# Edge and node setup of a four-layer graph network in one block, with degrees counted by two digits of the row

### What does this kernel compute?

```python
src, dst = src[_o], dst[_o]            # _o = argsort(dst, stable)
deg = jnp.maximum(jax.ops.segment_sum(jnp.ones(dst.shape, jnp.float32), dst, num_segments=6250), 1.0)
h = jnp.maximum(_layernorm(x, axis=-1), 0.0)
x = x + _L0_gnn_ref(h, node_vec1, deg[:, None], edge_attr_4, edge_attr_10, ..., src, dst)
h = jnp.maximum(_layernorm(x, axis=-1), 0.0)
x = x + _L1_gnn_ref(h, ..., src, dst)
h = jnp.maximum(_layernorm(x, axis=-1), 0.0)
x = x + _L2_gnn_ref(h, src, dst, edge_weight, ...)
h = jnp.maximum(_layernorm(x, axis=-1), 0.0)
x = x + _L3_gnn_ref(h, edge_index, ...)
# in layer 0: deg_isqrt = 1 / sqrt(deg); f = fctp(h, W_li) * deg_isqrt; m = fctp(h, W_lm)
```

### Which lines change?

All setup blocks become one block. The tile firsts are read from the input dst, ahead of the pad copies. The gathers go by kind (seven for dst, seven for src, seven for weights), and the attribute buffers are doubled. The row of an edge is split into a high digit of 32 values and a low digit of 4; for four steps at a time TensorE multiplies the one-hots of the two digits (128 columns by 16), ScalarE copies out the blocks that belong to one step, and at the end eight fp32 multiplications by the one-hot of the node tile sum them into the degrees. The load of x starts once the weight gathers have landed, and its statistics run in the same block. The row arithmetic of the records keeps its form. Left out below: declarations, the moved loads of weights and node attributes, the transposes into lanes, the records, and the closing arithmetic.

```diff
@@ -870,335 +870,390 @@
...
-            sp.wait_ge(s_pad, 160)
-            with nc.allow_non_contiguous_dma(reason="one dst of each edge tile"):
-                sp.dma_start(frow_i[0:1, :], dst_pad.rearrange("(a t p) -> a t p", a=1, p=P)[:, :, 0]).then_inc(s_first, 16)
...
-                pool.indirect_dma_start(gdst[:, b, :], None, rows(dst_pad), at).then_inc(s_gd, 16)
-                pool.indirect_dma_start(gsrc[:, b, :], None, rows(src_pad), at).then_inc(s_gs, 16)
-                pool.indirect_dma_start(gw[:, b, :], None, rows(w_pad), at).then_inc(s_gw, 16)
...
-                    pool.wait_ge(s_tr, 3 * KB + 4 * b)
-                pool.indirect_dma_start(g4[:, :], None, rows(a4_pad), bass.IndirectOffsetOnAxis(ap=tki[:, b:b + 1], axis=0)).then_inc(s_g4, 16)
-                if b:
-                    pool.wait_ge(s_p10, b)
-                pool.indirect_dma_start(g10[:, :], None, rows(a10_pad), bass.IndirectOffsetOnAxis(ap=tki[:, b:b + 1], axis=0)).then_inc(s_g10, 16)
...
-            dve.wait_ge(s_ndr, 48)
-            dve.wait_ge(s_cp, 3 * KB)
-            with dve.Fori(0, K // 8) as i:
-                for h in range(2):
-                    dve.wait_ge(s_cn, 2 * i + h + 1)
-                    nc.vector.tensor_tensor(oh4[:, h, :, :], iota[:, :].unsqueeze(1).broadcast_to([P, 4, P]),
-                                            relS[:, ds(8 * i + 4 * h, 4)].unsqueeze(2).broadcast_to([P, 4, P]), ALU.is_equal)
-                    nc.vector.tensor_tensor(nh4[:, h, :, :], iota[:, 0:NT].unsqueeze(1).broadcast_to([P, 4, NT]),
-                                            nodeF[:, ds(8 * i + 4 * h, 4)].unsqueeze(2).broadcast_to([P, 4, NT]),
-                                            ALU.is_equal).then_inc(s_oh, 1)
...
-    with Stage() as sk:
...
-    load_nodes(x_sb, a["x"], N)
-    layernorm_stats(x_sb, rstd, shift)
...
+        FT, HC, HI, LO = E // P, P // 2, 32, 4
+        NG = KP // LO // 2
...
+                with nc.allow_non_contiguous_dma(reason="one dst of each edge tile"):
+                    sp.dma_start(first[0:1, 0:FT], a["dst"][0:FT * P].rearrange("(a t p) -> a t p", a=1, p=P)[:, :, 0]).then_inc(s_first, 16)
+                    sp.dma_start(first[0:1, FT:ET], a["dst"][FT * P:FT * P + 1].rearrange("(a t) -> a t", a=1)).then_inc(s_first, 16)
...
+                sp.wait_ge(s_gw, 16 * KB)
+                sp.dma_start(x_sb[:, 0:FULL, :], a["x"][0:FULL * P, :].rearrange("(t p) c -> p t c", p=P)).then_inc(s_x, 16)
...
+                pool.wait_ge(s_tk, 1)
+                pool.wait_ge(s_pad, 160)
+                for to, of, s in ((gdst, dst_pad, s_gd), (gsrc, src_pad, s_gs), (gw, w_pad, s_gw)):
+                    for b in range(KB):
+                        pool.indirect_dma_start(to[:, b, :], None, rows_of(of),
+                                                bass.IndirectOffsetOnAxis(ap=tki[:, b:b + 1], axis=0)).then_inc(s, 16)
+                for b in range(KB):
+                    if b > 1:
+                        pool.wait_ge(s_tr, 3 * KB + 4 * (b - 1))
+                    pool.indirect_dma_start(g4[b % 2][:, :], None, rows_of(a4_pad),
+                                            bass.IndirectOffsetOnAxis(ap=tki[:, b:b + 1], axis=0)).then_inc(s_g4[b % 2], 16)
+                    if b > 1:
+                        pool.wait_ge(s_p10, b - 1)
+                    pool.indirect_dma_start(g10[b % 2][:, :], None, rows_of(a10_pad),
+                                            bass.IndirectOffsetOnAxis(ap=tki[:, b:b + 1], axis=0)).then_inc(s_g10[b % 2], 16)
...
+                link(nc.vector.tensor_copy(gdst[:, :, :], three(relS)))
+                link(nc.vector.tensor_scalar(gdst[:, :, :], gdst[:, :, :], 2, None, ALU.arith_shift_right))
+                link(nc.vector.tensor_copy(hiF, gdst[:, :, :]))
+                link(nc.vector.scalar_tensor_tensor(loF, hiF, -float(LO), three(relS), ALU.mult, ALU.add))
+
+                def one_hots(b):
+                    for z in range(2):
+                        freed(dve, s_ch, 2 * b + z - 1)
+                        at = slice(HC * z, HC * z + HC)
+                        nc.vector.tensor_tensor(hiO[z][:, :, :], iota[:, 0:HI].unsqueeze(1).broadcast_to([P, HC, HI]),
+                                                hiF[:, b, at].unsqueeze(2).broadcast_to([P, HC, HI]), ALU.is_equal)
+                        nc.vector.tensor_tensor(loO[z][:, :, :], iota[:, 0:LO].unsqueeze(1).broadcast_to([P, HC, LO]),
+                                                loF[:, b, at].unsqueeze(2).broadcast_to([P, HC, LO]), ALU.is_equal).then_inc(s_oh, 1)
...
+                for n in range(NT // 2):
+                    if n == 0:
+                        dve.wait_ge(s_x, 32)
+                    for j in range(2):
+                        ins = nc.vector.bn_stats(bn[:, 2 * n + j, :], x_sb[:, 2 * n + j, :])
+                ins.then_inc(s_bn, 1)
+                dve.wait_ge(s_pc, 1)
+                nc.vector.tensor_copy(cnt[:, :], pC[:, :]).then_inc(s_deg, 1)
...
+                def chunk(b):
+                    freed(pe, s_ev, 4 * (b - 1))
+                    for z in range(2):
+                        pe.wait_ge(s_oh, 2 * b + z + 1)
+                        for g in range(HC // LO):
+                            at = (z * HC // LO + g) * LO * LO
+                            ins = nc.tensor.matmul(pB[b % 2][:, at:at + LO * LO],
+                                                   hiO[z][:, LO * g:LO * g + LO, :].rearrange("p s i -> p (s i)"),
+                                                   loO[z][:, LO * g:LO * g + LO, :].rearrange("p s i -> p (s i)"), start=True, stop=True)
+                        ins.then_inc(s_ch, 1)
...
+                for b in range(KB):
+                    pe.wait_ge(s_rel, b + 1)
+                    turn(relK[:, b, :])
+                chunk(0)
+                pe.wait_ge(s_src, 1)
+                for b in range(KB):
+                    turn(gsf[:, b, :])
+                chunk(1)
+                pe.wait_ge(s_gw, 16 * KB)
+                for b in range(KB):
+                    turn(gw[:, b, :])
+                for b in range(KB):
+                    pe.wait_ge(s_g4[b % 2], 16 * (b // 2) + 16)
+                    for c in range(4):
+                        turn(g4[b % 2][:, :].rearrange("k (e c) -> k c e", c=4)[:, c, :])
+                    if b + 2 < KB:
+                        chunk(b + 2)
...
+                            for s in range(LO):
+                                ins = nc.tensor.matmul(pC[:, :], lanes[:, h, s, :, :].rearrange("g i l -> g (i l)"), nhG[:, h, s, :],
+                                                       start=(h == 0 and s == 0), stop=(h == 1 and s == LO - 1))
+                        ins.then_inc(s_pc, 1)
...
+                def evacuate(b):
+                    act.wait_ge(s_ch, 2 * b + 2)
+                    for s in range(LO):
+                        at = slice(HI * s, HI * s + HI)
+                        nc.scalar.activation(digits[at, :, b * HI:(b + 1) * HI],
+                                             pB[b % 2][at, :].rearrange("p (g t l) -> p t l g", t=LO, l=LO)[:, s, :, :], ACT.Copy).then_inc(s_ev, 1)
...
```

More of the change, by code:

```diff
@@ L872, in build @@
             a4S = st0.sb("a4S", [P, 4, KP])
[L873 to L933, removed]
-                        sp.wait_ge(s_pad, 160)
-                        with nc.allow_non_contiguous_dma(reason="one dst of each edge tile"):
-                            sp.dma_start(frow_i[0:1, :], dst_pad.rearrange("(a t p) -> a t p", a=1, p=P)[:, :, 0]).then_inc(s_first, 16)
[L938 to L973, removed]
-                        pool.wait_ge(s_const, 4)
-                        pool.affine_select(out=ident[:, :], in_=ident[:, :], compare_op=ALU.not_equal, fill=1.0, base=0,
-                                           pattern=[[-1, P]], channel_multiplier=1).then_inc(s_const, 1)
-                        pool.wait_ge(s_tk, 1)
-                        for b in range(KB):
-                            at = bass.IndirectOffsetOnAxis(ap=tki[:, b:b + 1], axis=0)
-                            rows = lambda t: t.rearrange("(t q) -> t q", t=ET)
-                            pool.indirect_dma_start(gdst[:, b, :], None, rows(dst_pad), at).then_inc(s_gd, 16)
-                            pool.indirect_dma_start(gsrc[:, b, :], None, rows(src_pad), at).then_inc(s_gs, 16)
-                            pool.indirect_dma_start(gw[:, b, :], None, rows(w_pad), at).then_inc(s_gw, 16)
-                        for b in range(KB):
-                            if b:
-                                pool.wait_ge(s_tr, 3 * KB + 4 * b)
-                            pool.indirect_dma_start(g4[:, :], None, rows(a4_pad), bass.IndirectOffsetOnAxis(ap=tki[:, b:b + 1], axis=0)).then_inc(s_g4, 16)
-                            if b:
-                                pool.wait_ge(s_p10, b)
```

(185 more changed lines are left out.)

278 lines of the change are left out of this document (277 added, 1 removed).

### Where does the old version spend its time?

One profiled execution on the slowest core, in us unless ns is written; L12 is line 12 of the kernel. 1 busy time (PEld: TensorE's weight loads), 2 busy tenths in 40 slices (PEclk: granted clock), 3 DMA queues, 4 the chain that ended last, 5 costly groups with the idle time before them and its releaser, 6 DMA issues. The chain is left out here.

```text
span 6762.9 us, 85388 instructions
## 1 busy us (share of the span) xinstructions
PE 5162.5 (76%) x20275; PEld 3360.5 (50%) x20275; DVE 4920.5 (73%) x10938; ACT 2092.7 (31%) x5847; POOL 3683.6 (54%) x4676
## 2 busy tenths in 40 slices
PE   1358999999995788888847877776857777777576
PEld 1244444444454666666634433333445555655366
DVE  3947999999984577777775555555558788887765
ACT  1026888888872211111121000000211111111233
POOL 2004555555530588888806777776068777775010
PEclk7578999999998787778777667776967878778788
DMA  4032222322224444444423333332144333332201
GB/s 125 0 115 81 85 85 85 85 85 85 85 72 120 113 111 111 110 110 110 111 76 103 103 104 103 103 104 85 40 137 110 102 102 103 102 104 70 80 10 39
DMA packets 332330, 619.02 MB, mean 92 GB/s; under 512 B 94543, under 2 KB 207469, under 8 KB 331519
## 3 DMA queue, kind: packets, MB, share of 16 engines
q0 software_dynamic: 171200, 474.81, 25.6%
q1 hardware_dynamic: 153546, 133.33, 6.5%
q10 hardware_dynamic: 7200, 6.56, 0.3%
HBM read 554.07 MB, written 67.57 MB: 92 GB/s over the span
## 5 line engine op out<-in xcount | busy, mean ns | idle before, releaser
L290 POOL DMA_INDIRECT G<-table,ib x1760 | 1713.2, 973 | 412.3 <-issue 410.8
L1268 POOL DMA_INDIRECT G<-table,srcI x880 | 832.0, 945 | 1001.2 <-ACT zt L1292 595.7
L548 PE MATMUL pM<-G,one 128*128 128x260 f32 (+1 forms) x3520 | 1102.9, 444 | 231.4 <-DVE G L413 165.5
L423 DVE TENSOR_TENSOR acc<-acc,pM 128x260 f32 (+1 forms) x1760 | 758.3, 431 | 352.5 <-PE pM L548 213.8
L655 PE MATMUL pM<-G,one 128*128 128x256 f32 x1760 | 811.3, 567 | 253.2 <-issue 144.8
L193 POOL DMA_INDIRECT G<-table,ib x880 | 840.9, 956 | 234.9 <-issue 234.9
L1392 PE MATMUL pM<-zt,one 128*128 128x512 f32 x1760 | 935.3, 612 | 3.7 <-DVE zt L1340 2.1
L548 PEld LDWEIGHTS pM<-G,one 128*128 128x128 f32 x3520 | 664.7, 211 | 536.8 <-DVE acc L423 254.6
L1292 ACT ACTIVATE zt<-G,a4S 128x128 f32<-128x128 f32 x2640 | 856.5, 389 | 0.0
L655 PEld LDWEIGHTS pM<-G,one 128*128 128x128 f32 x1760 | 379.3, 259 | 671.5 <-DVE one L628 478.5
L635 DVE TENSOR_TENSOR acc<-acc,pM 128x256 f32 x880 | 370.3, 421 | 413.2 <-PE pM L655 408.4
(11 more groups left out here) (304 smaller groups left out, 7158.9 us busy)
## 6 DMA issues: line engine op xcount, KB each, us to landing
G<-table,ib POOLq DMA_INDIRECT x2640, 2.8
far<-step_rec SPq DMA_DIRECT2D x224, 64.0 KB
G<-table,srcI POOLq DMA_INDIRECT x880, 2.8
table<-row SPq DMA_DIRECT2D x100, 128.0 KB, 1.7
table<-row SPq DMA_DIRECT2D x50, 132.0 KB, 1.7
table<-row SPq DMA_DIRECT2D x50, 130.0 KB
base<-aux SPq DMA_DIRECT2D x50, 128.0 KB, 1.8
bs<-base SPq DMA_DIRECT2D x50, 128.0 KB, 2.7
```

The source lines that it names most:

```text
L290: pool.indirect_dma_start(G[:, par * C + j, 0:ROW], None, tab, bass.IndirectOffsetOnAxis(ap=ib[:, par * C + j:par * C + j + 1], axis=0)).t ...
L423: nc.vector.tensor_tensor(to, to, pM[j % R][:, :], ALU.add).then_inc(s_acc, 1)
L548: nc.tensor.matmul(pM[j % R][:, :], one[:, par * C + j, :], G[:, par * C + j, :], start=True, stop=True).then_inc(s_m, 1)
L1268: pool.indirect_dma_start(G[:, k % GS, :], None, table[0], bass.IndirectOffsetOnAxis(ap=srcI[:, k:k + 1], axis=0)).then_inc(s_g[k % GS], 16)
```

### How long did it take before?

| | |
|---|---|
| kernel, median of 3 runs | 6765.8 us (6765.04 to 6768.19) |
| profiled execution's own time, and its span | 6765.0 us, 6762.9 us |
| mean granted TensorE clock | 0.81 |
| busy over the span | PE 5162.5 us (76%), DVE 4920.5 us (73%), POOL 3683.6 us (54%), ACT 2092.7 us (31%) |

### Faster or slower?

The kernel now needs 4.2% less time.

The changed kernel takes 6484.6 us (6482.58 to 6488.04, 4 runs) beside 6767.0 us of the kernel before in the same session: a ratio of 0.958 (95% interval 0.957 to 0.960), 282 us less. The weights of the first node stage are read at 147.3 us of the span; before it was 421.57 us.

The account below looks back on a forecast made before the run. A serial setup was taken to bound the kernel; its new steps summed to the first node-stage weights being read near 150 us instead of 421.57, saving 272 us: 6765.8 - 272 = 6494 us, range 6470 to 6520.

Parts of the forecast that it names:

- The serial setup: Everything before the first node stage's weights are read, at 421.57 us; claimed to bound the kernel, with nothing behind it touched.
- The tile firsts: Early setup: no longer waiting for the pads (36.39 us before), they should land near 7 us.
- the search: Setup, behind the tile firsts: 24 us long before, to end near 31 us; gathers still wait for pads, about 33 us.
- The dst gathers: Setup, behind the pads: 21 gathers at 1.25 us each last to about 60 us, with dst there at 46 us.
- The old one-hots: VectorE's one-hots for the degrees in the old setup, behind the attribute loop: 228 us, 178 columns a step.
- The new ones: One-hots of 36 columns a step: 14 halves, 38 us in all, from about 52 us on, beside the gathers.
- The doubled attribute rounds: Seven setup rounds, 8.7 us each before; bounded by traffic with x, 17 MB from 60 us, ending near 120 us.
- Statistics: Statistics of x in the setup, 18.6 us long before, to end at about 120 us, with the rounds.
- lanes and sums: Setup step behind the attribute rounds and statistics, forming the degrees: 5 us.
- closing rows: Arithmetic for the rows of the records, behind lanes and sums: 14 us.
- store: Store of the records at the setup's end: 9 us, then a barrier and the weights read near 150 us.
- The rival: Long stages: TensorE granted about 5% less, giving back some 260 us, ending at 6755 to 6790 us; no separate chance given.

### Why was the prediction right?

The change saved 282 us where 272 were forecast. The main cause is the form of the counting: VectorE's one-hots shrank from 178 columns a step (128 for the row, 50 for the node tile) to 36 (32 for the high digit, 4 for the low one), by the timeline from 193.5 us to 36.6. With the old one-hots alone put back into the new block the kernel took 6649.3 us instead of 6484.6, and the setup, up to the read of the first weights, 307.8 us instead of 147.3: 160.5 of the 274.2 us that the setup gained. (6.7 us of the 160.5 are a pause in which the old one-hots waited, by way of TensorE, for a late gather.) The other 113.7 us are gained with the old one-hots as well, by the one block and its new order.

Three parts of that rest were measured by putting each back alone. Counting behind the gathers instead of beside them makes the setup 46.2 us longer, x loaded behind the attribute rounds 25.1 us, the tile firsts read behind the pads 22.4 us. They need not add up to the 113.7 us, since each was undone in the presence of the others and of the new one-hots; what the absent barriers, the doubled buffers and the records beside the rest give was not taken apart.

Point by point:

- The serial setup bounds the kernel there, and nothing behind it changes. Right: 274.2 of the 280.5 us of span are the setup. The part behind it took 6335.1 us against 6341.3, and 6327.9 to 6339.7 us in five variants of the changed kernel, each with one thing put back or left out ahead of it.
- The tile firsts were to land near 7 us and the search to end near 31. They were in use at 5.77 and the tile numbers stood at 27.0; the gathers then waited for the pads until 35.49, 2.5 us later than forecast.
- The dst gathers were to be there at 46 us and the one-hots to start near 52. The data came at 51.96, 6 us late, of which 2.5 us are the later pads and the rest the landing behind the seventh issue. Then 9.4 us of VectorE's arithmetic on rows and digits lie ahead of the one-hots, where 6 had been allowed, and they started at 61.35. It cost little: with no counting at all the setup is only 9.2 us shorter, because the rounds beside it end only 1.4 us earlier without it.
- The old one-hots were put at 228 us of the setup. That is the sum of their durations; neighbours overlap, and by the timeline they took 193.5 us. This is the term that was mis-sized most, and it did no harm, since the forecast built the new setup up from its own parts and did not subtract the old one-hots. The new ones were sized at 38 us from the old ones' cost per column and per instruction; the durations add up to 37.9 and take 36.6.
- The doubled attribute rounds, bounded by traffic together with x, were to end near 120 us. The last copy ended at 120.9, so the time was right, but in part by luck. The forecast had 17 MB from 60 us on at 270 to 300 GB/s; the traffic set in near 67 us and ran at 308 GB/s until 122, with the DMA engines 87% busy: the late start and the higher rate offset each other. And traffic is not all that binds the rounds. The store of the first round was asked for only at 86.0, behind the issue of x on the same queue, and ScalarE stood 9.9 us for it. With x loaded behind the rounds they ended 10.7 us earlier, where its 6.4 MB at 308 GB/s would make 21 us (an estimate from these two numbers).
- Statistics near 120 (measured 121.1), lanes and sums 5 us (4.6 of waiting behind the statistics), closing rows 14 (12.6), store 9 (9.1): the weights at 147.3 us where 150 was forecast. The kernel ended 9.4 us below the forecast of 6494 us; 2.7 of them are the setup, and the others lie in the main in the part behind it, which varies by more (6327.9 to 6339.7 us) with nothing changed there.
- The rival, in which TensorE enters the long stages in another state and is granted some 5% less there, is not seen. It does enter them in another state, at a granted clock of 1.00 (2.4 GHz) instead of 0.50 (1.2 GHz), and the stages take 6335.1 us instead of 6341.3. With the old one-hots put back it enters at 0.50 as before and needs 6330.3 us for them. In the kernel before, the granted clock was 0.80 over the first 20 us of these stages and 1.00 over the next 80. So within the 12 us by which these stages vary, the clock at the entry does not show in their time.

### What carries over to other kernels?

A one-hot costs by its width (0.36 us for 200 columns here, 2.28 us for 2048): splitting an index into two digits and letting TensorE form their product replaces the sum of wide one-hots by a sum of narrow ones, and here that was 160 of the 274 us that the setup gained. A block of serial stages is worth merging where different engines end each stage, but how much a stage hides depends on which engine is last: the old counting, put beside the gathers, was still VectorE's to finish, while the new counting costs 9.2 us there. Before sizing a merge, list what each queue issues in order: a long load ahead of a short store on one queue delayed the store, and through it the next round.

### What did the runs show of the hardware?

VectorE's one-hots slow the gathers that GpSimd issues. In the changed kernel an issue takes 0.94 us by itself, but up to 3.02 us beside the 2.29 us one-hots, in the timeline:

```profile
60.19 0.94 POOL L1000 DMA_INDIRECT gw<-w_pad,tki  x1 [0.30 <-issue]
...
61.43 3.02 POOL L1000 DMA_INDIRECT gw<-w_pad,tki  x1 [0.30 <-issue]
...
63.89 2.28 DVE L1065 TENSOR_TENSOR hiO<-iota,recK 128x2048 bf16<-128x2048 f32 x1
...
64.76 2.23 POOL L1005 DMA_INDIRECT g<-a_pad,tki  x1 [0.30 <-issue]
```

With the digits moved behind the rounds the issues of the same attribute gathers take 0.94 to 0.95 us. Nine issues of the changed kernel began within a 2.29 us one-hot, and all nine ended 0.80 to 0.84 us after the end of that one-hot: the one at 64.76 ended at 66.99, and its one-hot at 63.89 + 2.28 = 66.17. The Trainium skill, on the page "SBUF — State Buffer", section "SBUF: two separate sides", says that VectorE and GpSimd share a pair of ports as an exclusive lock: of a VectorE operation with two SBUF inputs and a GpSimd operation that reads SBUF, whichever starts first holds it for the whole instruction, and the other is blocked. The traces agree for these one-hots, which read two tensors from SBUF, and these issues, which read the tile numbers from it: the issues come through when the one-hot in which they began is over.

With the old one-hots in the new place it went further. Eleven issues took 0.94 to 1.46 us beside them, but two did not come through until VectorE's stream of two-input operations broke off; the timeline of GpSimd, and VectorE's first one-hot behind the pause:

```profile
118.20 1.44 POOL L1002 DMA_INDIRECT g<-a_pad,tki  x1 [47.03 <-PE pT L1144]
120.88 82.55 POOL L1006 DMA_INDIRECT g<-a_pad,tki  x1 [1.24 <-ACT c L1198]
203.74 0.95 POOL L1002 DMA_INDIRECT g<-a_pad,tki  x1 [0.30 <-issue]
...
209.29 0.69 DVE L1058 TENSOR_TENSOR oh<-iota,relS 128x512 bf16<-128x512 f32 x1 [6.67 <-PE pC L1151]
...
213.84 51.85 POOL L1006 DMA_INDIRECT g<-a_pad,tki  x1 [1.29 <-ACT c L1198]
```

The first ended at 203.43, 0.8 us after the last one-hot before a pause (202.26 + 0.36 = 202.62). The second ended at 265.69, 0.8 us after the last comparison of two tensors (263.80 + 1.07 = 264.87). The next issue starts at 203.74, so the long spans are no fault of the record. By the rule of the Trainium skill a blocked issue waits for one instruction; these two waited through 93 and 57 pairs of one-hots. Why these two and not the others beside the same stream stays open. The first of them also made the pause that ended it: the next gather was issued behind it, at 203.74, TensorE stood 6.7 us for that gather, and the one-hots stood 6.67 us for TensorE. That is what the two cost this kernel. The rounds that they delayed ended at 275.6 us, before the statistics at 286.5 us.
